# Moving the shared feed-forward of eleven token tiles into a written-out stage loop

## The edit

The stage loop is written out for all steps on every engine. In steps 4 to 14 the shared feed-forward of tile n-4 runs inside the step (`early`, INLOOP = 11 tiles); tiles 11 to 13 take the places that tiles 0 to 3 had in steps 17 and 18, tiles 14 and 15 stand behind the loop. For the tiles in the loop `shared_down` writes bank 5. ScalarE loads the silu table and then the other one again in each of these steps. `sg` and `saT` get buffers of their own, the shared weights are loaded in step 1, and `onesf` shrinks from 128 to 16 columns.

```diff
-FILL = 5
+INLOOP = 11
-        sg, saT = kblk_flat[:, 0:SIP], kblk_flat[:, SIP:2 * SIP]
+        sg, saT = sb("sg", [P, SIP])[:], sb("saT", [P, SIP])[:]
+        def early(n):
+            return n - 4 if 4 <= n < 4 + INLOOP else None
         def loop1(eng, body):
-            for n in range(AHEAD + 1):
-                body(n, lambda k, n=n: k <= n)
-            with eng.Fori(AHEAD + 1, T - 1) as n:
-                body(n, lambda k: True)
-            for n in range(T - 1, T + AHEAD):
-                body(n, lambda k, n=n: n - k < T)
+            for n in range(T + AHEAD):
+                body(n, lambda k, n=n: 0 <= n - k < T)
# sync engine, step
-                if isinstance(n, int) and n == AHEAD:
+                if n == 1:
                     sp.dma_start(sup_s[:], supw).then_inc(S["sw_in"], 16)
# ScalarE, step: behind the eviction of xn2T, ahead of that of p1T
+                if early(n) is not None:
+                    act.preload_act_table_set("silu_and_others")
+                    shared_silu(early(n))
+                    act.preload_act_table_set("natural_log_exp_and_others")
                 if drain(n, 2):
                     act.preload_act_table_set("silu_and_others")
-                    shared_silu(0)
+                    shared_silu(INLOOP)
...
# ScalarE, behind the loop
-            shared_silu(FILL - 1)
-            with act.Fori(FILL, T) as t:
-                shared_silu(t)
+            shared_silu(T - 2)
+            shared_silu(T - 1)
# VectorE
-                dve.tensor_tensor(tile_of(xres, t), SB[2][:, 0:D], tile_of(xres, t), op=ALU.add).then_inc(S["xs_done"], 1)
+                dve.tensor_tensor(tile_of(xres, t), (B5 if t < INLOOP else SB[2])[:, 0:D], tile_of(xres, t), op=ALU.add).then_inc(S["xs_done"], 1)
# VectorE, step: behind qT, ahead of the reciprocal of av
+                if early(n) is not None:
+                    shared_product(early(n))
# VectorE, step: behind ln_stats(1, a), ahead of maxima(b, 0)
+                if early(n) is not None:
+                    shared_sum(early(n))
...
# VectorE, behind the loop
-            shared_product(FILL - 1)
-            shared_sum(FILL - 2)
+            shared_sum(T - 3)
+            shared_product(T - 2)
             dve.wait_ge(S["cnt_done"], 1)
...
-            shared_product(FILL)
-            shared_sum(FILL - 1)
+            shared_sum(T - 2)
+            shared_product(T - 1)
...
-            with dve.Fori(FILL + 1, T) as t:
-                shared_product(t)
-                shared_sum(t - 1)
             shared_sum(T - 1)
# TensorE
             def shared_up(t):
+                pe.wait_ge(S["xn3T_kept"], t + 1)
# TensorE, shared_down
-                    last = pe.matmul(SB[2][:, 0:D], saT[:, j * P:j * P + P], sdown_s[:, j, :], start=j == 0, stop=j == SC - 1)
+                    last = pe.matmul((B5 if t < INLOOP else SB[2])[:, 0:D], saT[:, j * P:j * P + P], sdown_s[:, j, :], start=j == 0, stop=j == SC - 1)
# TensorE, step: behind the transposes of prob, ahead of those of xn2
+                if early(n) is not None:
+                    if first(early(n)):
+                        pe.wait_ge(S["sw_in"], 32)
+                    pe.wait_ge(S["prob_done"], 2 * c + 2)
+                    shared_up(early(n))
# TensorE, step: behind the product with wosum, ahead of the scores
+                if early(n) is not None:
+                    pe.wait_ge(S["oT1_ev"], min(n + 1, T))
+                    shared_down(early(n))
# TensorE, step: the transposes of o2
                     pe.wait_ge(S["o2_done"], c + 1)
+                    if early(n) is not None:
+                        pe.wait_ge(S["xs_done"], early(n) + 1)
...
# TensorE, behind the loop
-            shared_up(FILL - 1)
-            shared_down(FILL - 2)
+            shared_down(T - 3)
+            shared_up(T - 2)
...
-            shared_up(FILL)
-            shared_down(FILL - 1)
+            shared_down(T - 2)
+            shared_up(T - 1)
...
-            with pe.Fori(FILL + 1, T) as t:
-                shared_up(t)
-                shared_down(t - 1)
             shared_down(T - 1)
```

More of the change, by code:

```diff
@@ L84, in decoder_kernel @@
         identb = sb("identb", [P, P], BF16)
-        onesf = sb("onesf", [P, P])
+        onesf = sb("onesf", [P, E])
         freq = sb("freq", [P, 2])
@@ L197, in decoder_kernel @@
         tabT = sb("tabT", [1, 2, P], I32)
-        kblk_flat = kblk[:].rearrange("p f b h k -> p (f b h k)")
-        sg, saT = kblk_flat[:, 0:SIP], kblk_flat[:, SIP:2 * SIP]
+        sg, saT = sb("sg", [P, SIP])[:], sb("saT", [P, SIP])[:]
         y = [cosT[:, D * k:D * k + D] for k in range(RING)]
@@ L318, in _ @@
             sp.dma_start(ctxK[:], ctxT[:, 0:P]).then_inc(S["ctxK_in"], 16)
-            for dst, src in ((inj, inject_rows), (tri, before), (ones, ones_b), (identb, identity_b), (onesf, ones_f),
+            for dst, src in ((inj, inject_rows), (tri, before), (ones, ones_b), (identb, identity_b), (onesf, ones_f[:, 0:E]),
                              (base_e, region_base), (iota, iota_e), (tokid, token_ids), (tileid, tile_ids), (pad, pad_rows)):
@@ L599, in step @@
                 if drain(n, 2):
-                    shared_silu(1)
+                    shared_silu(INLOOP + 1)
                     act.preload_act_table_set("natural_log_exp_and_others")
@@ L623, in step @@
                     probabilities(b, 0)
[L624 to L627, removed]
                 if drain(n, 3):
                     act.preload_act_table_set("silu_and_others")
-                    shared_silu(3)
+                    shared_silu(INLOOP + 2)
             loop1(act, step)
-            shared_silu(FILL - 1)
-            with act.Fori(FILL, T) as t:
-                shared_silu(t)
+            shared_silu(T - 2)
+            shared_silu(T - 1)
             def transposed(k, n):
@@ L886, in step @@
                 if drain(n, 2):
-                    shared_product(0)
+                    shared_product(INLOOP)
                 if first(a):
@@ L933, in step @@
                 if drain(n, 2):
-                    shared_product(1)
-                    shared_sum(0)
+                    shared_product(INLOOP + 1)
+                    shared_sum(INLOOP)
                 if live(3):
@@ L964, in step @@
                 if drain(n, 2):
-                    shared_product(2)
-                    shared_sum(1)
+                    shared_sum(INLOOP + 1)
                 if drain(n, 3):
-                    shared_product(3)
-                    shared_sum(2)
+                    shared_product(INLOOP + 2)
             def maxima(t, h):
@@ L1165, in step @@
                 if drain(n, 2):
-                    pe.wait_ge(S["sw_in"], 32)
-                    pe.wait_ge(S["xn3T_kept"], FILL)
-                    shared_up(0)
+                    shared_up(INLOOP)
+                if early(n) is not None:
[3 more added lines that the diff above has]
+                    shared_up(early(n))
                 if live(1):
@@ L1229, in step @@
                 if drain(n, 2):
-                    shared_up(1)
-                    shared_down(0)
+                    shared_up(INLOOP + 1)
+                    shared_down(INLOOP)
                 if live(2):
@@ L1280, in step @@
                 if drain(n, 2):
-                    shared_up(2)
-                    shared_down(1)
+                    shared_down(INLOOP + 1)
                 if drain(n, 3):
-                    shared_up(3)
-                    shared_down(2)
+                    shared_up(INLOOP + 2)
                 if live(2):
@@ L1305, in _ @@
             loop1(pe, step)
-            shared_up(FILL - 1)
-            shared_down(FILL - 2)
+            shared_down(T - 3)
+            shared_up(T - 2)
             pe.wait_ge(S["macc_done"], T)
             pe.matmul(B5[:, 0:E], ones[:], macc[:], start=True, stop=True).then_inc(S["cnt_done"], 1)
-            pe.wait_ge(S["xn3T_kept"], T)
-            shared_up(FILL)
-            shared_down(FILL - 1)
+            shared_down(T - 2)
+            shared_up(T - 1)
             pe.wait_ge(S["tcols_done"], 1)
```

## What the kernel has to compute

```python
x = x + attention(layernorm(x))                       # 32 sequences of 64 tokens
x = x + cross_attention(layernorm(x), ctx, positions)
xt = layernorm(x)
cw = combine_weights(xt, gate_w)                      # top 2 of 4 groups, then top 4 of the experts
out = sum(cw[:, e:e+1] * (swiglu(xt @ up_w[e].T) @ down_w[e].T) for e in range(16))
out = out + swiglu(xt @ shared_up_w.T) @ shared_down_w.T   # 256 -> 2 * 352 -> 256
return x + out
```

## Where the time went without the edit

| engine | busy us | share of the span |
|---|---|---|
| PE (TensorE matmul) | 550.3 | 82% |
| PEld (TensorE weight load) | 430.1 | 64% |
| DVE (VectorE) | 365.1 | 54% |
| ACT (ScalarE) | 241.4 | 36% |
| POOL (GpSimd) | 276.4 | 41% |

### Its profile

The page is one execution under the profiler, slowest core; times in us unless marked ns, Lnnn a source line. Parts: engine busy times, 40 slices in busy tenths (PEclk is TensorE's granted clock), DMA queues, the critical chain, the costliest instruction groups (busy, mean ns, idle before and its releaser), DMA issues.

```text
span 675.0 us, 15205 instructions
## 1 busy us (share of the span) xinstructions
PE 550.3 (82%) x4345; PEld 430.1 (64%) x4346; DVE 365.1 (54%) x1314; ACT 241.4 (36%) x702; POOL 276.4 (41%) x271
## 2 busy tenths in 40 slices
PE   2077778788878788878878799899999999999940
PEld 2066666666766667666668699677666666666630
DVE  5546888777788887788854532232233323332215
ACT  2444444434444443444324111133333333333310
POOL 1412224545534544544523500045555555555540
PEclk9989999988899998899889899999999999999985
DMA  8500422212222221222510123046656666656559
GB/s 264 184 12 14 130 69 86 85 44 89 92 69 82 92 62 64 92 84 80 178 54 34 63 100 104 0 63 103 101 97 98 102 103 99 97 96 106 95 85 336
DMA packets 63370, 64.29 MB, mean 95 GB/s; under 512 B 16112, under 2 KB 57456, under 8 KB 63216
## 3 DMA queue, kind: packets, MB, share of 16 engines
q1 hardware_dynamic: 48608, 43.60, 21.7%
q0 software_dynamic: 14448, 19.31, 17.5%
q10 hardware_dynamic: 288, 1.05, 0.4%
HBM read 35.71 MB, written 28.23 MB: 95 GB/s over the span
## 4 chain that ended last, share of the span: by engine, by line
PE 66%; DVE 12%; ACT 8%; issue 6%; DMA 4%; SPq 3%; DVEq 1%; POOL 0%; ACTq 0%; POOLq 0%
PE scores L1340 14%; PE scores L1349 13%; PE bank L1191 6%; PE scores L1116 5%; PE bank L1066 4%; PE bank L1080 3%; DVE mS L973 3%; PE scores L1126 3%; PE bank L1239 3%; PE scores L1356 3%; PE bank L1072 2%; PE scores L1095 2%; PE bank L1105 2%; ACT prob L533 2%; PE bank L1213 2%
## 5 line engine op out<-in xcount | busy, mean ns | idle before, releaser
L1340 PE MATMUL scores<-up_s,xn1T 128*128 x316 | 106.6, 460 | 0.7 <-ACT xn1T L642 0.7
L483 POOL DMA_INDIRECT acc<-cosT,sinT x40 | 62.4, 1560 | 100.5 <-DVE cosT L1034 92.6
L1349 PE MATMUL scores<-down_s,xn2T 88*128 x316 | 88.8, 403 | 1.6 <-DVE cosT L1034 1.5
L458 POOL DMA_INDIRECT routed<-xrow,sloti x64 | 63.1, 986 | 62.7 <-DVE sloti L814 48.1
L483 POOL DMA_INDIRECT acc<-cosT,probT x39 | 60.6, 1555 | 43.6 <-DVE cosT L1034 36.5
L442 POOL TENSOR_TENSOR kT<-kr,ks 128x256 f32<-128x256 f32 x16 | 11.6, 725 | 150.8 <-DVE ks L980 150.8
L1349 PEld LDWEIGHTS scores<-down_s,xn2T 88*128 88x128 f32 x316 | 53.5, 189 | 20.8 <-issue 14.8
L1340 PEld LDWEIGHTS scores<-up_s,xn1T 128*128 128x128 f32 x316 | 53.7, 190 | 17.6 <-issue 0.9
L650 ACT ACTIVATE xn2T<-scores 88x256 f32<-88x256 f32 x79 | 30.0, 380 | 72.4 <-PE scores L1356 72.4
L1072 PE MATMUL bank<-ident,prob 128*128 128x128 f32 x256 | 40.6, 296 | 17.3 <-ACT prob L533 16.5
L1191 PE MATMUL bank<-xn2T,xwq_s 128*128 128x128 f32 x256 | 43.4, 340 | 13.6 <-ACT xn2T L577 13.6
(11 more groups left out here) (190 smaller groups left out, 1068.0 us busy)
## 6 DMA issues: line engine op xcount, KB each, us to landing
up_s<-in_upw SPq DMA_DIRECT2D x16, 352.0 KB
sinT<-routed SPq DMA_DIRECT2D x40, 136.5 KB, 2.5
probT<-routed SPq DMA_DIRECT2D x39, 136.5 KB, 2.5
acc<-zeros SPq DMA_DIRECT2D x34, 128.0 KB, 1.9
down_s<-in_downw SPq DMA_DIRECT2D x16, 176.0 KB
routed<-pad SPq DMA_DIRECT2D x17, 136.5 KB, 2.3
ctxV<-in_ctxT SPq DMA_DIRECT2D x32, 64.0 KB, 2.1
xn3T_all<-acc SPq DMA_DIRECT2D x4, 512.0 KB, 6.3
```

Source lines behind the costliest of these rows:

```text
L458: pool.indirect_dma_start(routed, bass.IndirectOffsetOnAxis(ap=sloti[:, k:k + 1], axis=0), xrow[:], None).then_inc(S["scattered"], 16)
L483: pool.indirect_dma_start(acc[k % 2], bass.IndirectOffsetOnAxis(ap=xg[k][:, D:D + 1].bitcast(I32), axis=0), y[k], None, compute_op=ALU.add ...
L1340: last = pe.matmul(SB[0][:, 0:2 * INTER], xgT[:, h * P:h * P + P], up_s[:, bass.ds(e, 1), h, :].rearrange("p a n -> p (a n)"), start=h == ...
L1349: last = pe.matmul(SB[1][:, 0:D], aT[:, h, :], down_s[:, bass.ds(e, 1), h, :].rearrange("p a n -> p (a n)"), start=h == 0, stop=h == 1)
```

## A guess before measuring

The prediction took in-order TensorE to bound the loop and the pad stores with the first gather to bound the stretch behind it. From 677.4 us, it added 33 and subtracted 20, 1.6 and 2: 687 us, 8 in 10 between 674 and 698.

## Measured

Change in run time: +0.87%.

The kernel after takes 683.23 us (median of 14 runs, 680.32 to 688.6), the kernel before 677.4 us (14 runs, 672.64 to 681.42) beside it: a ratio of 1.0087, 95% interval 1.006 to 1.0114. It is slower by 0.9%. The profiled execution took 684.1 us; its span is 682.2 us, 7.2 more than before. Every ratio here compares fast runs alone: 4 of the 31 runs of the kernel before that stand beside the experiments were slow, over 1.5% above its fastest, and without them its median there is 677.72 us and not 678.28.

A forecast was written before the change was run, and what follows sets the result against it.

The forecast's parts named there:

- The gain behind the loop: Between loop and routed stage: first routed transposes move from 433.75 to about 413.6, a gain of 20 us.
- The half tile: In the last stages of the loop: half a shared tile less, saving some 1.6 us.
- The price of a tile in the loop: In the stage loop: each shared tile comes in at 4.0 us and costs about 3.0 us, eleven cost 33.
- the two waits behind the new products: TensorE in a pass: the tile's first matmuls can fill only the waits of 0.18 and 0.87 us.
- The table loads: ScalarE in the loop: two table loads of 1.28 us fit into its idle time.
- The clock: TensorE: being fuller, it may hold its clock better, a gain of perhaps 2 us.
- TensorE is the fullest engine: Stage loop before the change: TensorE busy for 15.46 of 19.20 us a pass, waiting about 3.7 us in six gaps.
- The rival: Stage loop: nearly all 3.7 us of gaps close, a tile costs 0.3 us, kernel 659 us; no separate chance given.

## Afterwards

### Why the prediction was right, and which of its terms were not

The prediction was 687 us with a range from 674 to 698; slower by over 1% had the chance 0.56, a time within 1% had 0.28. The kernel went from 677.4 to 683.23 us, slower by 0.9%: inside the range, and just inside the second of these classes. Direction and mechanism held: eleven shared tiles cost more in the loop than ten of them saved behind it, though by less than forecast. In the profiled execution they cost 20.6 us and saved 18.0, for 31 and 21.6 in the sum. Of the 7.2 us by which its span grew, 4.6 lie in the first steps and the routed stage, which the sum left out. The loop came out 10.4 us cheaper than forecast and the rest 8.2 us dearer, so that the sum came within 4 us is in part luck.

**The main cause.** TensorE does about the same work on a tile in the loop as behind it (3.7 us for 4.0), and in the loop it finds only 1.1 us of waits a tile to hide in: a pass grew from 19.15 to 21.75 us at full clock. Behind the loop the ten tiles filled 40 us, but 20 of these were spent beside the sixteen pad stores and the first gather, which take 22 us with or without them. So half of the work that was moved had been free where it stood. With six tiles in the loop and five more behind it, the kernel took 0.9944 of the time before, for 1.0087 with eleven; with half of the pad stores issued by a second queue it took 0.9979. Both show that the pad stores set the gap behind the loop.

**The gain behind the loop: 20 us expected, and 1.6 more.** The chain from the first pad store to the first routed transposes shrank by 19.5 us (41.8 to 22.3), as expected. The half tile (1.6 us) that the last steps were to save did not show: the whole stretch from step 14 to the first routed transposes shrank by 18.0 us. In those last steps TensorE's clock was lower than before (0.84 for 0.92 just ahead of the table of tiles), which is seen in the trace and was not tested.

**The price of a tile in the loop: 3.0 us expected.** It is 2.6 us at full clock: a tile keeps TensorE busy for 3.7 us in the loop, where the prediction took 4.0 from behind it, and 1.1 us of waits close. Beside passes of the same written-out loop that hold no tile (18.95 us at full clock) it is 2.8. That the two waits behind the new products close, 1.05 us, and that the others stay, was right. The table loads, twice 1.28 us, fit into ScalarE's time but for 0.15 us of waiting; with the loads left out a pass was only 0.23 us shorter. The Trainium skill (ScalarE: Activation LUTs, section What ACT_TABLE_LOAD costs) gives about 1283 ns for a load and about 1380 ns more for a drain at each switch; the trace agrees with the first figure (1.28 us) and shows none of the second, the activation after the load starting 0.01 us behind it.

**The clock: 2 us expected, 8 measured.** This is the term with the largest error, and the prediction named no row for its 2 us. In the profiled execution before, the clock fell to 0.50 (1.2 GHz) behind TensorE's wait of 0.87 us for `xn2T` in five of eleven passes, and each such pass took 1.6 us longer. The other six had the same wait and kept the clock; what decides between them stays open. The first matmuls of the shared tile close this wait, and all eleven passes after run at 1.00 (2.4 GHz). So in these two executions eleven tiles cost 11 * 2.6 - 5 * 1.6 = 20.6 us together, and not the 31 that were forecast; the measured difference of the eleven passes is 20.59 us. With three idle products in that wait, and no shared tile moved, the eleven passes took 210.75 us for 218.70, and the whole kernel 0.9901 of the time before, some 6.7 us less (4.1 to 9.3). The change paid for part of its price with this clock. The number of falls varies: with the loop only written out, ten of eleven passes fell; with six shared tiles in the loop, one of the five passes without a tile. The Trainium skill (TensorE: Matmul & The Clock Gate, section HAM oscillation) tells of a kernel in which TensorE waits for a transfer between its tiles and its clock falls behind every such wait. The trace agrees in part: the wait here is for ScalarE's `xn2T` and not for a transfer, and the clock fell behind it in five passes of eleven.

**What the prediction left out.** The first steps took 2.67 us more and the routed stage 1.96 us more in the profiled execution. Of the first steps' share 1.1 us lie ahead of step 1's product of `mT` and `inj`, and these are not shown to come from the change: this product came at 55.70 us in the kernel before and at 57.78 with the idle products, although the code of the two is the same up to there. The other 1.6 us are step 3, which holds no shared tile and still has the wait of 0.87 us: it took 20.88 us at 0.92 for 19.30 at 1.00. In the traces of all five kernels with the loop written out it took 20.8 to 21.2 us, also where the shared weights were loaded as before; so it may belong to the writing out, which one trace of each kernel does not show. The routed stage began slowly behind the 22 us in which TensorE waits for the first gather: four products took 2.71 us for 1.45. This does come from the change: with six tiles in the loop, and so without that wait, the same products took 1.45 us and the stage 241.7 us, for 241.25 before and 243.21 after.

**Statements that were wrong or idle.** "TensorE is the fullest engine" of a pass was not what its row said: VectorE was busy for 15.65 us and TensorE for 15.46. The waits are five a pass and not six. The argument needed only that TensorE runs in order and that the products behind the new ones wait for it, which the trace of the kernel after bears out. The rival, that nearly all 3.7 us of waits close, failed where the prediction said: it held that the waits behind the scores (for `prob`, `mstack` and `o2T`) move with the work, and over two passes they took 5.2 us before and 4.8 after.

### What to carry to other kernels

Before work is moved off a stretch, look at what runs beside it: here a chain of 22 us of stores and a gather hid under 40 us of products, so only half of them was worth moving, and six tiles in the loop (0.9944 of the time before) beat eleven (1.0087). Read the granted clock pass by pass, not by its mean over the span: the mean fell from 0.955 to 0.926 while the loop's rose to 1.00. Where passes of one loop come in two lengths with two clocks, find the wait ahead of the fall; work of any kind put there may pay for itself.

### What was not expected of the hardware

Three products without a use, 0.94 us in a wait of 0.87 us, made a pass no longer and kept the clock at 1.00 in eleven passes of eleven; the kernel gained 1%. And two queues that store at the same time halve the issue (8.3 us for 17.3) but lengthen each store's landing from 2.3 to about 4.1 us, so 1.8 us of the expected 8.7 were lost.
